# Two solving products of a chunked delta rule, contracted over 64 rows in place of 128

## The chip, the cores and the metric

The kernel runs on one core of one Trainium2 chip. The metric is the time of the whole program on the device in microseconds (us), the median of several executions; lower is better. Engines are named as the profile names them: PE is TensorE (matrix products; PEld is its loading of weights), DVE is VectorE, ACT is ScalarE, POOL is GpSimd, SP issues the transfers.

## What is computed

The program is a whole small model: a convolutional mixer, a state-space layer, a mixture of experts, a layer pair with the delta rule, and a second mixture of experts. The change touches only the delta rule, which runs in two layers, each over 16 sequences of 254 tokens with 8 heads of 64 features. The reference, cut to it:

```python
def delta_rule(q, k, v, beta):
    def step(W, inp):
        qt, kt, vt, bt = inp
        wk = jnp.einsum('bhde,bhe->bhd', W, kt)
        v_new = bt * (vt - wk)
        W = W + jnp.einsum('bhd,bhe->bhde', v_new, kt)
        out = jnp.einsum('bhde,bhe->bhd', W, qt)
        return (W, out)
    W0 = jnp.zeros((bsz, H, D, D), dtype=q.dtype)
    _, outs = jax.lax.scan(step, W0, (q, k, v, beta))
    return outs

def fast_ff(x, ln_g, ln_b, slow_w, out_w):
    h = layer_norm(x, ln_g, ln_b)
    qkvb = jnp.einsum('sbi,oi->sbo', h, slow_w).reshape(slen, bsz, H, 3 * D + 1)
    q, k, v, beta = jnp.split(qkvb, [D, 2 * D, 3 * D], axis=-1)
    q = jax.nn.softmax(q, axis=-1)
    k = jax.nn.softmax(k, axis=-1)
    beta = jax.nn.sigmoid(beta)
    attn = delta_rule(q, k, v, beta)
    o = jnp.einsum('sbd,od->sbo', attn.reshape(slen, bsz, H * D), out_w)
    return x + o
```

## The kernel before

The function `fast_weights` (one call for each of the two layers) does not scan token by token. A sequence is cut into two chunks of 127 tokens, called lanes (u is 0 or 1). Inside a chunk the new values of all tokens are the solution of a triangular system, one for each head: the program makes the matrix of the system, inverts its 32x32 blocks on the diagonal on DVE (`go_on`, lines 2182 and 2189), joins blocks to 64x64 inverses with products on PE, and then applies these.

The order of the work is written out by hand. Each engine runs `stage(b, ...)` once for every b; in a stage it prepares batch b (projections, softmax, transposes, the matrix), inverts blocks of batch b-1, and substitutes, that is solves and gives outputs, for batch b-2. There are 14 stages of each layer that do all three; two more at each end do a part. The stage of PE, in order, with the names and lines that matter here:

- `project` for k, beta and q (line 1764), `project_v(0)` (1775), `project_out` (1956), then `turn` of kb (1787, a transpose)
- `below_blocks` (1833): 32 products on 32x32 tiles, then `turn` of k
- `corner_blocks` (1849): 32 products on 32x32 tiles, which complete the 64x64 inverses in the tile `x_t`; then `turn` of k and of kb
- `solve_first(0)` (1863): for each head, the first 64 rows of the solution from the upper 64x64 inverse and the right-hand side `rhs`
- `sum_a(0)` (1802): the matrix for the batch that is being prepared, from pairs of 64-row products in the two row halves of the array
- `join_rest(0)` (1876): 64x64 products that carry the first 64 rows of the solution over to the other rows; DVE adds them to `rhs` (2147)
- `sum_a(1)` (1802), `solve_second(0)` (1888): the other 64 rows of the solution; `project_v(1)` (1775), `next_state` (1900), `first_outputs` (1926), `carry` (1911)
- the same solving steps for lane 1, `solve_first(1)`, `join_rest(1)`, `solve_second(1)`, with transposes of q and `sum_qk` (1818) between them, then `second_outputs` (1939, 1946) and `sum_qk` again

A last stage of a layer that only substitutes runs the solving steps one behind the other, with nothing between them.

`x_t` is cleared once at the start and then written in its four 32x32 blocks on the diagonal and in two more, one in each 64x64 half. So for the columns of one half, the 64 rows of the other half hold zeros, always. Before the change both solving products contract over all 128 rows, zeros included. ACT copies the solution out (2033). All products are in float32; the trace shows each as two MATMUL records, so the 8 products of one solving step stand as x16.

Of the kernel before, what the change touches and what calls it, by code (L numbers as in the profile page):

```python
# [36 lines left out]
NH, D = 8, 64  # L37
# [1505 lines left out]
def fast_weights(k, layer, weights, loaded, n_loaded):  # L1543
# [29 lines left out]
    with ExitStack() as ctx:  # L1573
        def sb(name, shape, dt=F32):
            return ctx.enter_context(nc.sbuf_tensor(f"{tag}_{name}", shape, dt))
# [26 lines left out]
        rhs = per("rhs", [128, NH, D])  # L1602
# [7 lines left out]
        x_t = sb("x_t", [128, LANES, 2, NP, 128])  # L1610
# [4 lines left out]
        bank = ctx.enter_context(nc.psum_tensor(f"{tag}_p", [128, 8, 512], F32))  # L1615
# [4 lines left out]
        half = lambda r: slice(64 * r, 64 * r + 64)  # L1620
# [5 lines left out]
        SOLVE, REST, OUT, PROJECT = 0, 1, 2, 1  # L1626
# [111 lines left out]
        def _(pe):  # L1738
# [5 lines left out]
            def settle():  # L1744


                pe.wait_ge(loaded, n_loaded)

            def stage(b, par, prepares, inverts, substitutes):
# [104 lines left out]
                def solve_first(u):  # L1854

                    if not substitutes:
                        return
                    settle()
                    if u == 0:
                        pe.wait_ge(s["corner_upper"], batches)  # L1860
                    pe.wait_ge(s["rhs"], upto[u])
                    for h in range(NH):
                        mm = pe.matmul(bank[half(0), SOLVE, h * D:(h + 1) * D], x_t[:, u, h % 2, h // 2, half(0)],
                                       rhs[u][:, h, :], start=True, stop=True, tile_position=(0, 0))
                    mm.then_inc(s["first_sum"], 1)

                def join_rest(u):
# [13 lines left out]
                def solve_second(u):  # L1881

                    if not substitutes:
                        return
                    settle()
                    pe.wait_ge(s["rest"], upto[u])
                    for h in range(NH):
                        mm = pe.matmul(bank[half(1), SOLVE, h * D:(h + 1) * D], x_t[:, u, h % 2, h // 2, half(1)],  # L1888
                                       rhs[u][:, h, :], start=True, stop=True, tile_position=(0, 64))
                    mm.then_inc(s["second_sum"], 1)  # L1890

                def next_state():
# [79 lines left out]
                turn("k", 1, k_rows[1], TURN_K[1], "rows_k", "shift_k", c + 2)  # L1972
                turn("kb", 1, kb_last, TURN_KB[1], "kb", "k_t", c + 1)
                solve_first(0)
                sum_a(0)
                join_rest(0)
                sum_a(1)
                solve_second(0)
                project_v(1)
                next_state()  # L1980
                first_outputs(0, NH)
                carry()
                turn("q", 0, q_rows[0], TURN_Q[0], "rows_q", "k_t", c + 2)
                solve_first(1)
                turn("q", 1, q_rows[1], TURN_Q[1], "rows_q", "a_t", c + 2)
                join_rest(1)
                sum_qk(0, 0)
                sum_qk(0, 1)
                solve_second(1)
                second_outputs()  # L1990
                sum_qk(1, 0)
# [507 lines left out]
```

## Time and profile before

| what | value |
|---|---|
| median of 3 runs (lowest, highest) | 2832.88 us (2831.8, 2836.68) |
| the profiled execution, its time | 2837.27 us |
| the profiled execution, its span from first to last instruction | 2835.2 us |
| PE busy | 2336.6 us, 82% of the span |
| DVE busy | 1906.0 us, 67% |
| ACT busy | 1225.4 us, 43% |
| mean granted clock of PE | 0.896 of full speed |

The profile comes from one execution; its own time lies 2.07 us above its span. The granted clock has two levels here, 1.00 (2.4 GHz) and 0.50 (1.2 GHz); a mean between them tells how long it stood at each. A matrix product's record runs from its start to its modelled end, and the next may start before it ends.

### The profile page before, as it was taken

How to read it: one execution, taken by the hardware profiler on the slowest of the kernel's cores; microseconds unless marked ns; L12 is line 12 of the kernel's file. 1: busy time of each engine (PE TensorE's matmuls, PEld its weight loads, DVE VectorE, ACT ScalarE, POOL GpSimd, SP SyncE). 2: the span in 40 equal slices, each digit the busy share in tenths (PEclk: the TensorE clock that was granted, in tenths of full speed). 3: DMA queues.
4: the chain of work that ended last, by engine and by line, in shares of the span. 5: the costliest groups of instructions: out<-in, count | busy, mean ns of one | idle time of the engine just before them, and what ended most of it. 6: DMA issues, size and time to landing. Idle time of an engine off the chain costs nothing. (4 is left out here: it accounts for less than half of the span.)

```text
span 2835.2 us, 42760 instructions
## 1 busy us (share of the span) xinstructions
PE 2336.6 (82%) x15946; PEld 1380.6 (49%) x15946; DVE 1906.0 (67%) x4350; ACT 1225.4 (43%) x2009; POOL 649.4 (23%) x612
## 2 busy tenths in 40 slices
PE   6757878777777999995989999879598999986698
PEld 2232333333233444433667777654377777764443
DVE  2346777777846777766888888713689888872332
ACT  4555555555543222243444444335244444433332
POOL 0004777777730000002122211100222121210000
PEclk9878999999888999997999889889799889988699
DMA  1000000000010000001232222210122222221000
GB/s 36 0 10 1 0 1 0 0 1 0 1 45 0 0 1 0 0 28 24 49 53 46 46 46 46 46 27 0 28 49 50 46 46 46 46 46 29 0 0 30
DMA packets 280814, 65.81 MB, mean 23 GB/s; under 512 B 272969, under 2 KB 274466, under 8 KB 280226
## 3 DMA queue, kind: packets, MB, share of 16 engines
q1 hardware_dynamic: 280610, 63.09, 11.2%
q8 instruction: 128, 2.10, 0.3%
q14 instruction: 76, 0.62, 0.1%
HBM read 44.20 MB, written 18.86 MB: 22 GB/s over the span
## 5 line engine op out<-in xcount | busy, mean ns | idle before, releaser
L999 POOL TENSOR_TENSOR ma_hc<-ma_state,ma_c 128x508 f32<-128x508 f32 x256 | 297.3, 1189 | 176.7 <-DVE ma_state L1099 117.6
L2182 DVE TENSOR_TENSOR fw_lane_x<-fw_lane_x,fw_lane_p 128x126 f32<-128x126 f32 (+22 forms) x992 | 299.0, 301 | 25.7
L2189 DVE TENSOR_TENSOR fw_lane_p<-fw_lane_a,fw_lane_x 128x126 f32<-128x126 f32 (+22 forms) x992 | 272.3, 274 | 33.0 <-DMA fw_lane_a<-fw_a_dram 7.5
L1099 DVE TENSOR_TENSOR_SCAN ma_state<-ma_da,ma_ps_dbx 128x510 f32<-128x510 f32 x176 | 204.0, 1201 | 81.6 <-issue 80.8
L847 PE MATMUL ma_ps_y<-ma_hc,const 128*128 128x508 f32 x480 | 229.4, 604 | 0.0
L1204 ACT ACTIVATE ex_sig<-ex_gate,ex_gate_scaled 128x508 f32<-128x508 f32 x128 | 87.5, 683 | 271.4 <-PE ex_gate L1174 271.4
L1764 PE MATMUL fw_p<-fw_w,xn 128*127 128x512 f32 (+1 forms) x384 | 143.0, 518 | 30.5 <-POOL fw_x_t L1711 21.0
L2033 ACT ACTIVATE fw_u_new<-fw_p 64x512 f32<-64x512 f32 x128 | 75.6, 591 | 213.9 <-PE fw_p L1888 176.5
L1707 POOL MEMSET fw_k_rows<- 128x512 f32 x4 | 2.1, 525 | 665.0 <-POOLq L81 665.0
L1723 POOL TENSOR_TENSOR fw_kb_first<-fw_k_rows,fw_kb_scale 127x512 f32<-127x512 f32 x32 | 33.4, 1043 | 499.4 <-DVE fw_kb_scale L2140 499.4
L847 PEld LDWEIGHTS ma_ps_y<-ma_hc,const 128*128 128x128 f32 x480 | 93.4, 197 | 102.2 <-issue 87.6
L1165 PE MATMUL ex_total<-ex_weighted,ex_down 128*128 128x508 f32 x256 | 130.7, 592 | 10.8 <-DVE ex_weighted L1229 10.8
L1218 DVE SCALAR_TENSOR_TENSOR ex_gelu<-ex_gate,ex_bias,ex_sig 128x508 f32<-128x508 f32 x128 | 95.6, 747 | 63.6 <-ACT ex_sig L1204 63.6
L1174 PE MATMUL ex_gate<-xn,ex_gate_up 128*128 128x508 f32 x256 | 131.8, 596 | 5.1 <-PEq L81 5.1
L1178 PE MATMUL ex_up<-xn,ex_gate_up 128*128 128x508 f32 x256 | 130.8, 593 | 0.0
L1729 POOL TENSOR_TENSOR fw_q_rows<-fw_q_rows,fw_total_q 127x512 f32<-127x512 f32 x64 | 66.8, 1044 | 257.6 <-DVE fw_total_q L2134 257.4
L965 ACT ACTIVATE ma_da<-ma_dt,ma_a 128x508 f32<-128x508 f32 x176 | 115.2, 708 | 6.8 <-DVE ma_dt L1049 6.7
L1086 DVE TENSOR_TENSOR ma_ps_dbx<-ma_ps_b,ma_dtx 128x508 f32<-128x508 f32 x176 | 112.0, 683 | 6.0 <-PE ma_ps_b L821 5.3
L2007 ACT ACTIVATE fw_k_rows<-fw_k_rows 127x512 f32<-127x512 f32 x64 | 40.3, 630 | 172.4 <-DVE fw_k_rows L2122 172.4
L2064 ACT ACTIVATE fw_below<-fw_p 32x512 f32<-32x512 f32 x64 | 37.6, 588 | 176.2 <-PE fw_p L1833 175.9
L826 PE MATMUL ma_ps_c<-ma_bc,select 128*128 128x508 bf16 x128 | 52.8, 413 | 73.2 <-ACT ma_c L948 45.7
L2147 DVE TENSOR_TENSOR fw_rhs<-fw_rhs,fw_p 64x512 f32<-64x512 f32 x64 | 44.3, 692 | 100.0 <-PE fw_p L1876 99.9
(319 smaller groups left out, 5212.6 us busy)
## 6 DMA issues: line engine op xcount, KB each, us to landing
fw_lane_a<-fw_a_dram SPq DMA_DIRECT2D x64, 256.0 KB, 3.8
fw_a_dram<-fw_a_t SPq DMA_DIRECT2D x128, 64.0 KB, 1.9
fw_x_dram<-fw_lane_x SPq DMA_DIRECT2D x64, 128.0 KB, 2.9
fw_x_rows<-fw_x_dram SPq DMA_DIRECT2D x128, 64.0 KB, 2.2
fw_x_t<-fw_x_dram SPq DMA_DIRECT2D x128, 64.0 KB, 2.2
x_in<-in_x SPq DMA_DIRECT2D x4, 512.0 KB
ex_gate_up<-in_gate_up SPq DMA_DIRECT2D x1, 2048.0 KB
out<-h SPq DMA_DIRECT2D x1, 2032.0 KB, 6.2
```

The lines of the kernel that those rows point to most:

```text
L847: pe.matmul(y_sum[h][:, 0:W2], k.ident, hc[(2 * n + h) % 8][:, :], start=False, stop=n == DS - 1).then_inc(s["y_add"], 2 if n - 1 in PAIRE ...
L965: act.activation(dst[:, :, 1:L + 1], two(dt[u][h][:, :]), ACT.Exp, scale=a[:, h, n:n + 1]).then_inc(s["da"], 1)
L999: pool.tensor_tensor(two(hc[m % 8][:, :]), state[m % 4][:, :, 1:L + 1], two(c_kept[n % 4][:, :]), ALU.mult).then_inc(s["hc"], 1)
L1086: dve.tensor_tensor(dbx[h][:, :, 1:L + 1], two(b_all[:, 0:W2]), two(dtx[u][h][:, :]), ALU.mult).then_inc(s["dbx"], 1)
L1099: dve.tensor_tensor_scan(line(state[m % 4][:, :, :]), line(decay), line(driven), 0.0, ALU.mult, ALU.add).then_inc(s["scan"], 1)
L1165: pe.matmul(total[:, 0:W2], down[:, e, j, :], weighted[n % 2][:, :], start=False, stop=n == NHF - 1).then_inc(s["downed"], 1)
L1174: pe.matmul(gate[j][:, 0:W2], gate_up[:, e, j * H:(j + 1) * H], x, start=True, stop=True).then_inc(s["gated"], 1)
L1178: pe.matmul(up[j][:, 0:W2], gate_up[:, e, I0 + j * H:I0 + (j + 1) * H], x, start=True, stop=True).then_inc(s["upped"], 1)
L1218: dve.scalar_tensor_tensor(gelu[j][:, :], gate[j][:, 0:W2], bias[:, e, j:j + 1], sig[j][:, :], ALU.add, ALU.mult).then_inc(s["gelu"], 1)
L1764: pe.matmul(bank[0:C, bk, u * NH:u * NH + n] if name == "beta" else bank[0:C, bk, 0:n], chunk_of(b, u), w[:, at:at + n], start=True, stop= ...
L2182: dve.tensor_tensor(below, below, p, ALU.add).then_inc(inverted[j], 1)
L2189: dve.tensor_tensor(p, lane_a[1 - par][:, j:j + 1, j + 1:BLOCK].to_broadcast(shape), lane_x[1 - par][:, 0:shape[1], j:j + 1].to_broadcast( ...
```

## The change

The contraction of the two solving products is cut from all 128 rows to the 64 rows of their own half, and the second one's tile position goes from row 0 to row 64, to stand where its operands are. The column position, the outputs, the number of products, the waits and the signals are the same.

```diff
 def solve_first(u):
                     for h in range(NH):
-                        mm = pe.matmul(bank[half(0), SOLVE, h * D:(h + 1) * D], x_t[:, u, h % 2, h // 2, half(0)],
-                                       rhs[u][:, h, :], start=True, stop=True, tile_position=(0, 0))
+                        mm = pe.matmul(bank[half(0), SOLVE, h * D:(h + 1) * D], x_t[half(0), u, h % 2, h // 2, half(0)],
+                                       rhs[u][half(0), h, :], start=True, stop=True, tile_position=(0, 0))
...
 def solve_second(u):
                     for h in range(NH):
-                        mm = pe.matmul(bank[half(1), SOLVE, h * D:(h + 1) * D], x_t[:, u, h % 2, h // 2, half(1)],
-                                       rhs[u][:, h, :], start=True, stop=True, tile_position=(0, 64))
+                        mm = pe.matmul(bank[half(1), SOLVE, h * D:(h + 1) * D], x_t[half(1), u, h % 2, h // 2, half(1)],
+                                       rhs[u][half(1), h, :], start=True, stop=True, tile_position=(64, 64))
```

`half(r)` is the slice of rows (or columns) 64r to 64r + 63. The list of instructions of every engine, with operations, output shapes and order, is the same before and after: the change moves none.

## Rows read from the trace of the kernel before

**Rows 1.** Both layers: us, busy PE PEld DVE ACT POOL (count), granted clock, DMA.

```profile
1340.00:1893.00 553.00, 486.75 (x6199) 386.21 (x6200) 441.88 (x1349) 233.61 (x406) 95.13 (x98) 0.89 0.25 44
2040.00:2603.00 563.00, 490.17 (x6236) 388.72 (x6234) 451.30 (x1366) 234.42 (x407) 95.42 (x99) 0.89 0.25 45
```

**Rows 2.** Single stages, from one start of `below_blocks` to the next, columns of rows 1.

```profile
1421.20:1454.00 32.80, 29.29 (x400) 22.80 (x400) 29.68 (x91) 15.27 (x27) 6.80 (x7) 1.00 0.27 49
1623.40:1657.70 34.30, 31.74 (x402) 25.23 (x403) 29.74 (x91) 15.68 (x27) 6.79 (x7) 0.90 0.28 50
1657.70:1691.50 33.80, 31.72 (x400) 25.16 (x401) 29.66 (x91) 15.62 (x27) 6.80 (x7) 0.90 0.25 47
2365.20:2400.40 35.20, 33.19 (x400) 26.58 (x400) 29.64 (x91) 15.62 (x27) 6.79 (x7) 0.85 0.26 46
```

**Rows 3.** Timeline of PE in one stage: start, us, line, shapes, count.

```profile
1657.67 1.29 PE L1833 MATMUL fw_p<-fw_x_turned,fw_a_t 32*32 32x32 f32 x64 [0.87 <-issue]
1660.32 1.92 PE L1849 MATMUL fw_p<-fw_x_t,fw_below 32*32 32x32 f32 x64 [0.31 <-ACT fw_below L2064]
1663.08 1.06 PE L1787 MATMUL fw_p<-const,fw_kb_last 128*128 128x128 f32 x4
1664.07 1.77 PE L1863 MATMUL fw_p<-fw_rhs,fw_x_t 128*64 128x64 f32 x16
1665.76 1.16 PE L1802 MATMUL fw_p<-fw_k_t_first,fw_kb_t 64*128 64x128 f32 x16
1666.85 1.14 PE L1876 MATMUL fw_p<-fw_u_new,fw_a_t 64*64 64x64 f32 x16
1667.93 1.16 PE L1802 MATMUL fw_p<-fw_k_t_last,fw_kb_t 64*128 64x128 f32 x16
1669.02 1.15 PE L1888 MATMUL fw_p<-fw_rhs,fw_x_t 128*64 128x64 f32 x16
1670.09 1.13 PE L1775 MATMUL fw_p<-fw_w,xn 128*127 128x512 f32 x2
1671.15 0.69 PE L1900 MATMUL fw_p<-fw_u_new,fw_kb_first 128*64 128x64 f32 x16
```

**Rows 4.** Windows in that stage and in a closing stage, columns of rows 1.

```profile
1654.00:1658.60 4.60, 3.06 (x71) 2.36 (x71) 3.22 (x10) 0.00 (x0) 2.04 (x2) 1.00 0.72 112
1658.60:1665.40 6.80, 6.49 (x105) 5.66 (x99) 6.53 (x21) 5.83 (x11) 3.09 (x3) 0.50 0.03 6
1665.50:1671.70 6.20, 6.20 (x90) 4.99 (x90) 4.80 (x15) 3.40 (x5) 0.67 (x1) 1.00 0.00 0
1825.90:1842.90 17.00, 11.17 (x178) 9.47 (x178) 9.23 (x31) 4.13 (x7) 0.00 (x0) 0.50 0.14 22
1843.00:1850.60 7.60, 5.08 (x74) 4.33 (x73) 3.87 (x13) 2.54 (x5) 0.00 (x0) 1.00 0.01 2
```

**Rows 5.** Timeline of PE in that closing stage.

```profile
1833.96 1.94 PE L1863 MATMUL fw_p<-fw_rhs,fw_x_t 128*64 128x64 f32 x16 [0.72 <-issue]
1836.63 1.94 PE L1876 MATMUL fw_p<-fw_u_new,fw_a_t 64*64 64x64 f32 x16 [0.73 <-issue]
1839.44 1.94 PE L1888 MATMUL fw_p<-fw_rhs,fw_x_t 128*64 128x64 f32 x16 [0.88 <-DVE fw_rhs L2147]
1841.31 1.92 PE L1775 MATMUL fw_p<-fw_w,xn 128*127 128x512 f32 x2
```

**Rows 6.** Lines 1863, 1876 and 1888: ns of one MATMUL, min/median/max.

```profile
L1863 PE MATMUL fw_p<-fw_rhs,fw_x_t x1024: 221/222/369, 1358.5 to 2588.4; 128*64 128x64 f32 x171
L1876 PE MATMUL fw_p<-fw_u_new,fw_a_t x1024: 218/218/337, 1362.1 to 2590.3; 64*64 64x64 f32 x171
L1888 PE MATMUL fw_p<-fw_rhs,fw_x_t x1024: 222/222/340, 1364.3 to 2592.3; 128*64 128x64 f32 x171
```

**Rows 7.** Timeline: `sum_a(0)` of another stage, all of it at 1.2 GHz.

```profile
2066.04 2.08 PE L1802 MATMUL fw_p<-fw_k_t_first,fw_kb_t 64*128 64x128 f32 x16
```

**Rows 8.** What DVE waited for: us in total, times, longest.

```profile
DVE fw_rhs L2147 <- PE fw_p L1876: 99.9, 61, 10.4
```

## The prediction

> **What bounds the kernel now.** I read the time by stretches first. Each of the two delta-rule layers lasts some 555 us, and PE works 486.75 of 553.00 us in one and 490.17 of 563.00 us in the other, more than DVE (441.88 and 451.30) [rows 1]. Then single stages: PE has about 31.7 us of work in 34, and runs it in the written order, so what PE takes longer for moves everything behind it; DVE, with 29.7 us, hangs on PE inside the stage, since its addition to `rhs` waits for `join_rest` [rows 2, 8].
>
> The same rows show what makes one stage longer than another. The one with a granted clock of 1.00 lasts 32.80 us, two with 0.90 last 34.30 and 33.80 us, one with 0.85 lasts 35.20 us; the number of PE's records is the same within three [rows 2]. So a part of most stages runs at 1.2 GHz. Both layers have a mean of 0.89 [rows 1]: 2 x 0.11 of 1116 us, 246 us in all, or 7.7 us for each of 32 stages.
>
> Where this part lies is told by windows and timeline together. Before 1658.6 PE stood idle for some time (3.06 us of work in 4.60) and then ran the 32-row products of `below_blocks`; there the clock fell. From 1658.6 to 1665.4 it stood at 0.50 all the time, and from 1665.5 on at 1.00 [rows 4]. What PE did in the low part: transposes over 128 rows, the 32-row products of `corner_blocks`, and from 1664.07 on `solve_first(0)`, over 128 rows [rows 3]. So the rise came while the very products ran that the change narrows. A closing stage shows the other side: there `solve_first`, over 128 rows, stood between 32-row and 64-row products and waits, and the clock was low for 17 us, through `join_rest` (64 rows); it was back by 1843, after `solve_second` and `project_v(1)`, both over 128 rows, had followed each other [rows 4, 5].
>
> **The change part by part.** *The products themselves.* One record of `solve_first` or `solve_second`, over 128 rows, takes 222 ns in the median; one of `join_rest`, which is already 64x64, takes 218 ns [rows 6]. In the stage, 16 records span 1.15 us against 1.14 [rows 3]. There are 1024/16 = 64 groups for each of the two lines, so half the rows are worth between nothing and 128 x 0.01 = 1.3 us. I take nothing: PE streams as many columns as before. The tile at row 64, column 64 does not occur in this trace as a 64x64 product; the nearest row is `sum_a`, whose pairs use both row halves, and its 16 records of twice the columns go by in 1.16 us [rows 3], so I see no price there. No wait, signal, transfer or instruction is added or moved; what ACT and DVE do is the same.
>
> *The clock.* Here I expect the whole effect. After the change, what follows the fall is: 32-row products, transposes, then `solve_first(0)` over 64 rows, `sum_a(0)`, `join_rest(0)`, `sum_a(1)`, `solve_second(0)`, each of them made of 64-row products (in `sum_a` pairs of them share the array), and only then `project_v(1)` and `next_state` over 128 rows [rows 3]. I read rows 4 and 5 so: the clock came back when PE worked for a while over 128 rows, and not over narrower ones. The low part should then run on from 1665.4 to about `project_v(1)`, which stood at 1670.09.
>
> The price for one stage, from groups that ran wholly at 1.2 GHz less the same at 2.4 GHz: the three sixteenths of `solve_first(0)` that still lay behind the rise, 0.15 us; `sum_a` twice, 2 x (2.08 - 1.16) = 1.84 [rows 3, 7]; `join_rest(0)` 1.94 - 1.14 = 0.80; `solve_second(0)` 1.94 - 1.15 = 0.79; `project_v(1)` 1.92 - 1.13 = 0.79 [rows 3, 5]. That is 4.37 us. Nothing lies beside it that could hide it: from 1665.5 to 1671.7 PE worked 6.20 of 6.20 us [rows 4]. DVE doesn't hide it either: its two additions to `rhs` come after `join_rest`, so DVE is late by the same, and with it the masks and the next softmax. What is late next is the next batch's projections, thus the whole next stage.
>
> Bounds: from below, the stage at 0.85 against those at 0.90 gives what more low time has cost as a whole: it had 2 x 0.15 x 35.20 = 10.6 us of it against 6.8, and was 35.20 - 34.05 = 1.15 us longer [rows 2], 0.31 us for each low us. The low part grows by 6.2 + 4.4 = 10.6 us, so 3.2 us. From above, if the clock comes back only behind `next_state`: 0.69 us of work more [rows 3], at most doubled, so 5.0. I take 4.3, near the sum by groups, because the rows of these very instructions carry it.
>
> How often: the mean of 0.89 says that the low part is the rule in the stages, and it need not fall in each. I count all 28 full stages, since a longer stage gives no reason to skip it. The four closing stages that substitute alone (two in each layer) are low over most of their solving steps already; I give each 1.6 us, one solving group more at the low clock with its second one after [rows 5]. Sum: 28 x 4.3 + 4 x 1.6 = 126.8 us.
>
> *A rule against this reading.* In the low stretch PE was busy for 6.49 of 6.80 us, and still stood at 1.2 GHz [rows 4]. The Trainium skill, in "TensorE: Matmul & The Clock Gate", Part 1 on the HAM clock gate, says that the gate follows how busy PE has been of late. By that rule the narrower products, which keep PE busy as long as before, would leave the clock alone and the sum at 0, 2837 us; by the rows it is 127 us more. The trace doesn't bear the rule out in its plain sense, busy time; it could still be that products on few rows count as less busy, which is my reading.
>
> **The rivals.** (1) *The clock rises where it did.* If time at work is what counts, or 64 rows are as good as 128, nothing changes: the profiled execution's 2837, a median of 2833. For it: the records' lengths stay. Against it: busy stretches at 1.2 GHz [rows 4], and `join_rest` at 1.2 GHz from 1836.63 with no rise behind it [rows 5].
>
> (2) *The clock comes back inside the pairs of `sum_a`*, where two 64-row products fill the array together. Then the low part ends a few us later, as it did in the stage at 2365.20, which was 1.15 us longer than its like [rows 2]: 28 x 1.15 = 32 us, so 2865. Against it: these pairs are followed by `join_rest` and `solve_second`, which fill half the rows, and have gaps at each change of shape.
>
> (3) *The low part runs on to lane 1* and reaches `solve_first(1)` and the transposes of q. Then about as many groups more at the low clock, some 2 us a stage: 28 x 6.3 + 6 = 182, so 3015. Against it: `project_v(1)`, `next_state`, `first_outputs` and `carry` stand there, all over 128 rows.
>
> (4) *Faster.* A 64-row product leaves the other half of the rows free, and the neighbour's first or last record on that half could run beside it, as the pairs of `sum_a` do: 16 records of 128 columns in 1.16 us, where 16 of 64 columns on one tile take 1.15 [rows 3]. That hides one record at each group, about 1.16/16 = 0.07 us, and at 128 groups 9 us: 2824. It decides only if the clock stays as it is. Against it: `join_rest`, 64x64, stands between the same neighbours and its group goes to the next one in 1667.93 - 1666.85 = 1.08 us, `solve_second` in 1670.09 - 1669.02 = 1.07 [rows 3].
>
> **How the numbers follow.** Chances: the forecast 0.68, rival (1) 0.12, (2) 0.12, (3) 0.05, (4) 0.03. The sum is made against the profiled execution: 2837.27 + 126.8 = 2964; its time lies 4.4 us above the median of the runs, so I predict a median of 2960 us. The forecast's own range is 28 x 3.2 + 0 = 90 to 28 x 5.0 + 4 x 3.4 = 154 more, that is 2922 to 2987. A range that takes in rival (2) and leaves out (1), (3) and (4), 2 in 10, is 2855 to 2995. A measurement tells this kernel from no change beyond about 0.2%, 6 us: faster 0.03, same 0.12, slower 0.85.
>
> **What would show it.** Right: a mean granted clock of both layers near 0.78 in place of 0.89 (246 + 28 x 10.6 = 543 low us of 1243); in a full stage one low stretch of some 17 us in place of 6.8, from `below_blocks` to `project_v(1)` or `next_state`; full stages of some 38.4 us; and the median record of `join_rest(0)` and `sum_a` in lane 0 at its low length, with lane 1 as it was. Wrong on the clock: stages of 33 to 34 us with 0.90. Wrong on the size: low stretches of 17 us, but stages longer by less than 3 us, which would mean that waits which I don't see took it up, or that many stages miss the fall altogether since the longer stages shift it. Wrong on the products: the records of lines 1863 and 1888 at full clock longer than 222 ns, or their groups further apart than 1.08 us.

## The result and the profile after

The kernel with the change takes 2940.94 us (median of 4 runs, 2937.18 to 2957.23) against 2834.39 us (4 runs, 2831.8 to 2836.68): a ratio of 1.0381 with a 95% interval of 1.0354 to 1.0407, slower by 106.5 us. The profiled execution after is the longest of its four, 2957.23 us with a span of 2955.2; against the profiled one of before it is 120.0 us longer, and the accounts below are made between these two.

First the windows: whole layers and their last two stages, after and then before. Columns here and in all windows below: stretch, us, busy PE PEld DVE ACT POOL (count), granted clock, DMA share, GB/s.

```profile
1292.50:1957.00 664.50, 583.65 (x6400) 460.30 (x6400) 475.82 (x1440) 249.22 (x432) 108.49 (x112) 0.79 0.22 39
2060.90:2716.80 655.90, 571.83 (x6400) 450.44 (x6400) 475.43 (x1439) 248.41 (x432) 108.51 (x112) 0.80 0.22 40
1885.30:1957.00 71.70, 53.73 (x598) 44.24 (x598) 18.76 (x63) 15.71 (x28) 0.00 (x0) 0.62 0.09 14
```

```profile
1292.20:1895.40 603.20, 519.02 (x6400) 409.26 (x6400) 476.15 (x1440) 249.50 (x432) 108.64 (x112) 0.88 0.24 43
1997.30:2597.00 599.70, 516.26 (x6400) 406.30 (x6400) 475.68 (x1439) 249.54 (x432) 108.66 (x112) 0.88 0.24 44
1828.10:1895.40 67.30, 46.33 (x598) 38.69 (x598) 18.75 (x62) 15.71 (x28) 0.00 (x0) 0.71 0.09 14
```

The reader is to see that the two layers grew by 61.3 and 56.2 us, 117.5 of the 120.0, with the same 6400 records of PE in each; that DVE, ACT and POOL have the busy time that they had; and that PE alone, with its weight loads (PEld), has more: 120 us over both layers. The same instructions ran for longer.

What answers to [rows 1] and [rows 2]: both layers, and two stages that follow each other.

```profile
1340.00:1951.00 611.00, 547.78 (x6192) 434.54 (x6192) 441.79 (x1349) 233.07 (x406) 94.98 (x98) 0.79 0.22 40
2105.50:2719.00 613.50, 544.98 (x6232) 431.50 (x6232) 447.40 (x1365) 233.33 (x407) 95.00 (x98) 0.80 0.22 41
1662.10:1701.30 39.20, 36.70 (x400) 28.91 (x401) 29.65 (x91) 15.49 (x27) 6.78 (x7) 0.78 0.24 42
1701.30:1733.90 32.60, 29.26 (x400) 22.77 (x400) 29.65 (x91) 15.27 (x27) 6.79 (x7) 1.00 0.27 50
...
1665.90:1683.00 17.10, 17.10 (x126) 13.92 (x126) 13.61 (x41) 8.15 (x14) 2.70 (x3) 0.50 0.10 17
```

The clock of the layers fell from 0.89 to 0.79 and 0.80. The two stages stand for two kinds: 39.2 us with a clock of 0.78, and 32.6 us with 1.00, the first with 36.70 us of PE's work, the second with 29.26 for the same 400 records. The last row answers to [rows 4]: the low part of the first stage lasts from 1665.9 to 1683.0, at 0.50 throughout, and PE has not a moment's rest in it, 17.10 of 17.10 us.

The timeline of PE in that stage answers to [rows 3] (start, us, line, shapes, count):

```profile
1662.06 1.20 PE L1833 MATMUL fw_p<-fw_x_turned,fw_a_t 32*32 32x32 f32 x64 [0.55 <-issue]
...
1664.71 1.20 PE L1849 MATMUL fw_p<-fw_x_t,fw_below 32*32 32x32 f32 x64 [0.86 <-DVE r L2171]
1665.90 1.08 PE L1787 MATMUL fw_p<-const,fw_k_rows 128*128 128x128 f32 x4
1666.80 1.11 PE L1787 MATMUL fw_p<-const,fw_kb_last 128*128 128x128 f32 x4
1667.84 1.97 PE L1863 MATMUL fw_p<-fw_rhs,fw_x_t 64*64 64x64 f32 x16
1669.74 2.08 PE L1802 MATMUL fw_p<-fw_k_t_first,fw_kb_t 64*128 64x128 f32 x16
1671.74 1.96 PE L1876 MATMUL fw_p<-fw_u_new,fw_a_t 64*64 64x64 f32 x16
1673.64 2.08 PE L1802 MATMUL fw_p<-fw_k_t_last,fw_kb_t 64*128 64x128 f32 x16
1675.64 1.96 PE L1888 MATMUL fw_p<-fw_rhs,fw_x_t 64*64 64x64 f32 x16
1677.54 2.07 PE L1775 MATMUL fw_p<-fw_w,xn 128*127 128x512 f32 x2
1679.54 1.12 PE L1900 MATMUL fw_p<-fw_u_new,fw_kb_first 128*64 128x64 f32 x16
1680.45 1.92 PE L1926 MATMUL fw_p<-fw_qk,fw_u_new 128*64 128x128 f32 x16
1682.30 1.46 PE L1911 MATMUL fw_p<-fw_state,fw_k_t_last 128*127 128x128 f32 x8
...
1706.62 1.14 PE L1863 MATMUL fw_p<-fw_rhs,fw_x_t 64*64 64x64 f32 x16
```

All groups from `solve_first(0)` to `first_outputs` (line 1926) run at 1.2 GHz, the last three of them over 128 rows, and the clock comes back inside `carry` (line 1911). So it is in the other stages: in none of those with a low part does the clock come back in the 64-row groups, in one it does in `next_state`, in all others in `first_outputs` or `carry`. The last row is of the next stage: the same narrow products take 1.14 us there, at a clock that never fell. One more thing has moved: `below_blocks` and `corner_blocks`, which in [rows 3] took 1.29 and 1.92 us, take 1.20 each. In this stage the fall comes later, behind `corner_blocks`.

The records of the narrowed lines (ns of one, min/median/max) answer to [rows 6], and the last row to [rows 8] (us in total, times, longest):

```profile
L1863 PE MATMUL fw_p<-fw_rhs,fw_x_t x1024: 218/218/367, 1359.1 to 2704.1; 64*64 64x64 f32 x171
L1888 PE MATMUL fw_p<-fw_rhs,fw_x_t x1024: 218/218/363, 1366.9 to 2708.7; 64*64 64x64 f32 x171
...
DVE fw_rhs L2147 <- PE fw_p L1876: 213.3, 57, 12.9
```

At full clock a 64-row product takes 218 ns where the 128-row one took 222. DVE's wait for `join_rest` grew from 99.9 to 213.3 us: the lateness of PE shows up there, and not as work of DVE.

Counted over all 28 full stages (start of `below_blocks` to the next): before, their sum is 951.6 us, 34.0 on average; 18 are low for 6.8 us, six for 3.4, one for 10.2, and three not at all, these 32.6 to 32.8 us long. In 20 of the 25 with a low part the clock comes back inside `solve_first(0)`, in the other five in the two groups behind it. After, 21 stages have the fall (low for 17.1 us in eleven of them, 20.5 in nine, 13.7 in one) and take 39.5 on average, and 7 (three in the first layer, four in the second) have none and take 32.8: 1059.1 us in all, 107.5 more. The last two stages of the first layer, 71.7 against 67.3 us, add 4.4, and those of the second 66.8 - 62.5 = 4.3.

### The profile page after: what moved, and what is told of

It reads as the page before. It is cut to its first block and busy times, and to the rows that moved or that the text cites. A ratio compares the mean times of both kernels' runs of the same rounds, so it can differ in the third digit from the quotient of the medians.

```text
span 2955.2 us, 42760 instructions
## 1 busy us (share of the span) xinstructions
PE 2459.3 (83%) x15946; PEld 1476.4 (50%) x15946; DVE 1905.2 (64%) x4350; ACT 1224.1 (41%) x2009; POOL 648.5 (22%) x612
## 5 line engine op out<-in xcount | busy, mean ns | idle before, releaser
L2147 DVE TENSOR_TENSOR fw_rhs<-fw_rhs,fw_p 64x512 f32<-64x512 f32 x64 | 44.2, 691 | 213.5 <-PE fw_p L1876 213.3
L1013 POOL TENSOR_TENSOR ma_da<-ma_b_kept,ma_dtx 128x508 f32<-128x508 f32 x80 | 99.3, 1264 | 46.6 <-ACT ma_b_kept L955 46.6
```

The costliest lines, as they stand in the source:

```text
L1013: pool.tensor_tensor(da[h][(n + 2) % 4][:, :, 1:L + 1], two(kept[:, :]), two(dtx[u][h][:, :]), ALU.mult).then_inc(s["made"], 1)
```

## Experiments

Theory, as it stands in the prediction: the clock, once it has fallen at the 32-row products, comes back behind work over 128 rows and not behind narrower work that keeps PE as busy. Rivals: that it goes by how busy PE is, whatever the rows; that each product adds its own small price; that the new tile position costs something. In all experiments the comparison is with the kernel before on the same chip (its median there was 2834.8 to 2838.4).

**One product at a time.** `first_only` narrows `solve_first` alone, `second_only` narrows `solve_second` alone.

```diff
@@ solve_first @@
-                        mm = pe.matmul(bank[half(0), SOLVE, h * D:(h + 1) * D], x_t[:, u, h % 2, h // 2, half(0)],
-                                       rhs[u][:, h, :], start=True, stop=True, tile_position=(0, 0))
+                        mm = pe.matmul(bank[half(0), SOLVE, h * D:(h + 1) * D], x_t[half(0), u, h % 2, h // 2, half(0)],
+                                       rhs[u][half(0), h, :], start=True, stop=True, tile_position=(0, 0))
```

> Only solve_first is narrowed to 64 rows; solve_second keeps 128. Theory (clock): solve_first no longer lets the clock rise; it stays at 1.2 GHz through sum_a(0), join_rest(0) and sum_a(1), and comes back only in or behind solve_second(0), which is over 128 rows again. So most of the loss, 60 to 80 of the 107 us: 2894 to 2914, low stretches of some 13 us in place of 6.8 (before) and 17 to 20 (after), mean clock of the layers near 0.82. Rival (the narrow products themselves cost, each the same): half the loss, 2887, with low stretches of 6.8 us. Rival (busy time alone sets the clock): 2834, no change.

```diff
@@ solve_second @@
-                        mm = pe.matmul(bank[half(1), SOLVE, h * D:(h + 1) * D], x_t[:, u, h % 2, h // 2, half(1)],
-                                       rhs[u][:, h, :], start=True, stop=True, tile_position=(0, 64))
+                        mm = pe.matmul(bank[half(1), SOLVE, h * D:(h + 1) * D], x_t[half(1), u, h % 2, h // 2, half(1)],
+                                       rhs[u][half(1), h, :], start=True, stop=True, tile_position=(64, 64))
```

> Only solve_second is narrowed, at tile row 64, column 64; solve_first keeps 128 rows. Theory (clock): the clock rises in solve_first as before the change, so nearly nothing is lost: 2834 to 2848, stages of 33 to 34.5 us, mean clock of the layers 0.88 to 0.89; a little may be lost in the closing stages. Rival (the narrow products themselves cost, each the same, or the tile at row 64 does): half the loss or more, 2887 and above.

Measured: `first_only` 2940.82 us, ratio 1.038 (1.0358 to 1.0402), as slow as the whole change; `second_only` 2849.52, ratio 1.0057 (1.0036 to 1.0079). A full stage and its low part in `first_only`, then PE's timeline at the end of that low part:

```profile
1683.20:1720.80 37.60, 35.03 (x400) 27.97 (x401) 29.67 (x91) 15.61 (x27) 6.78 (x7) 0.82 0.24 43
1686.40:1700.10 13.70, 13.70 (x129) 11.81 (x123) 10.38 (x29) 7.00 (x12) 3.17 (x4) 0.50 0.01 2
```

```profile
1697.01 1.97 PE L1888 MATMUL fw_p<-fw_rhs,fw_x_t 128*64 128x64 f32 x16
1698.90 1.68 PE L1775 MATMUL fw_p<-fw_w,xn 128*127 128x512 f32 x2
1700.51 0.69 PE L1900 MATMUL fw_p<-fw_u_new,fw_kb_first 128*64 128x64 f32 x16
```

With `solve_second` over 128 rows again, the clock comes back inside `project_v(1)`, right behind it, and the low part is 13.7 us where it was 17.1. In all 24 full stages with a low part the clock comes back in one of these two, in 4 inside `solve_second(0)` and in 20 inside `project_v(1)`. That is the step that the theory expected. The time missed its expectation (2894 to 2914), and the stages point to the reason: a stage with a low part takes 37.7 us in the mean and not 39.5, but 24 of the 28 have one where the whole change has 21. In the profiled executions the first outweighs the second, 1035 against 1059 us for the full stages; but that of `first_only` is the fastest of its four and that of the change the slowest of its four, and in the medians the two are equal.

In `second_only` the full stages sum to what they were (475.3 us in the first layer against 475.0), and its timeline shows the clock coming back about where it did before, here at the end of the 128-row `solve_first(0)`; `sum_a(0)` and the narrow `solve_second(0)` behind it are fast. The window is the last two stages of the first layer.

```profile
1697.32 1.97 PE L1863 MATMUL fw_p<-fw_rhs,fw_x_t 128*64 128x64 f32 x16
1699.22 1.18 PE L1802 MATMUL fw_p<-fw_k_t_first,fw_kb_t 64*128 64x128 f32 x16
...
1702.50 1.14 PE L1888 MATMUL fw_p<-fw_rhs,fw_x_t 64*64 64x64 f32 x16
```

```profile
1827.70:1898.80 71.10, 51.93 (x598) 42.81 (x598) 18.77 (x62) 15.71 (x28) 0.00 (x0) 0.65 0.08 13
```

Both lines have the same number of products, and one of them costs 106 us, the other 15. A price of each product, or of the tile position at row 64 and column 64, which only `solve_second` has, can't give that: what counts is which of the two stands where the clock used to come back. What `second_only` loses, which puts it 1.5 us above its expected range, lies outside the full stages: the last two stages of the first layer take 71.1 us at a clock of 0.65, where before they took 67.3 at 0.71, and those of the second are some 6 us longer, together 10 of the 13.5 us between the profiled executions.

**Half of one product.** `first_half_heads` narrows `solve_first` for heads 0 to 3 and leaves heads 4 to 7 over 128 rows.

```diff
-                        mm = pe.matmul(bank[half(0), SOLVE, h * D:(h + 1) * D], x_t[:, u, h % 2, h // 2, half(0)],
-                                       rhs[u][:, h, :], start=True, stop=True, tile_position=(0, 0))
+                        mm = pe.matmul(bank[half(0), SOLVE, h * D:(h + 1) * D], x_t[half(0) if h < 4 else slice(0, 128), u, h % 2, h // 2, half(0)],
+                                       rhs[u][half(0) if h < 4 else slice(0, 128), h, :], start=True, stop=True, tile_position=(0, 0))
```

> solve_first is narrowed for heads 0 to 3 alone; heads 4 to 7 and solve_second keep 128 rows. The shape of the products now changes inside the group, 64 times in the program, some 0.1 us each by the gap between groups of different shape: 6 us. Theory (the clock comes back once enough of the work is over 128 rows): the loss is not in proportion; the clock comes back in or just behind solve_first as before, 2838 to 2860. Rival (each narrow product costs its share): half of the 106 us that first_only lost, and 6 us: 2885 to 2900.

Measured: 2901.08 us, ratio 1.0226 (1.0194 to 1.0259). The number falls where the rival of a price for each product put it (2885 to 2900), and the theory's number (2838 to 2860) missed. The stages don't bear the rival out, though: they are not all longer by half as much, but of kinds. Two of them:

```profile
1675.00:1712.80 37.80, 35.23 (x403) 28.34 (x405) 29.71 (x91) 15.66 (x27) 6.78 (x7) 0.82 0.23 43
1783.60:1818.60 35.00, 32.21 (x402) 25.53 (x403) 29.66 (x91) 15.61 (x27) 6.79 (x7) 0.90 0.25 47
```

Twelve of the 28 have a long low part (13.7 us, one 17.1), nine have 6.8 us as before, two 10.2, and five none. In four of the stages with 6.8 us half the heads over 128 rows bring the clock back inside `solve_first(0)`, where it mostly came back before, in the other five a group or two later (as in the second one above, at 1793.7, as `join_rest(0)` begins), and in the stages with 13.7 us it is not back until `solve_second(0)` or just behind it. So half the work over 128 rows is sometimes enough and sometimes not; what decides it was not found.

**Work put into the gaps.** If rows count, then work over 128 rows that nothing needs should make the changed kernel faster. `narrow_filled` adds to the changed kernel one product ahead of `below_blocks` and one behind `corner_blocks`; nothing reads their results.

```diff
+                def filler(n):
+
+                    if not substitutes:
+                        return
+                    pe.wait_ge(s["out_t"], outputs_before)
+                    pe.matmul(bank[:, BELOW, 0:n], w_out[:, 0, :], w[:, 0:n], start=True, stop=True)
...
+                filler(512)
                 below_blocks()
                 turn("k", 0, k_rows[0], TURN_K[0], "rows_k", "shift_k", c + 1)
                 corner_blocks()
+                filler(512)
```

> Both products narrowed as in the change, and two products more in each stage that substitutes, of 512 columns over 128 rows, whose results nothing reads: one ahead of below_blocks, where PE waited for DVE, one behind corner_blocks. Each is 0.86 us of PE work at 2.4 GHz: 32 stages x 2 x 0.86 = 55 us of work added. Theory (clock): the work over 128 rows brings the clock back before the solving products or keeps it from falling: faster than the changed kernel in spite of the work added, 2840 to 2875, mean clock of the layers above 0.88. Rival (the narrow products cost): the same loss, and the added work on top where nothing hides it: 2941 to 2996. Rival (busy time alone sets the clock): the second filler adds its 0.86 us a stage, 2941 to 2970, since PE was busy there already.

The rival that speaks against this is that any work in these gaps would do. `narrow_filled_32rows` has the same two products at the same places with the same 512 columns, over 32 rows:

```diff
-                    pe.matmul(bank[:, BELOW, 0:n], w_out[:, 0, :], w[:, 0:n], start=True, stop=True)
+                    pe.matmul(bank[:, BELOW, 0:n], w_out[0:32, 0, :], w[0:32, 0:n], start=True, stop=True)
```

> The same kernel as narrow_filled (2868.9), both fillers of the same 512 columns at the same places, but over 32 rows in place of 128; nothing reads their results. Theory (the rows that the products fill): fillers on 32 rows do not bring the clock back, so the loss of the change stays and up to 55 us of added work come on top: 2940 to 3010, mean clock of the whole span 0.86 or less. Rival (busy time alone sets the clock): PE is busy as long as in narrow_filled, so 2860 to 2885, clock 0.90.

Measured: over 128 rows 2868.88 us, ratio 1.012 (1.0089 to 1.015), 72 us faster than the changed kernel without them. Over 32 rows 3050.63 us, ratio 1.0757 (1.0725 to 1.0789), 110 us slower than without them. Two stages of `narrow_filled` and PE's timeline in the second:

```profile
1632.80:1666.10 33.30, 30.76 (x407) 23.48 (x408) 29.93 (x91) 15.40 (x27) 6.80 (x7) 1.00 0.27 51
1666.10:1700.60 34.50, 32.38 (x407) 24.32 (x408) 29.78 (x92) 15.51 (x27) 6.80 (x7) 0.95 0.26 48
```

```profile
1669.72 1.97 PE L1965 MATMUL fw_p<-fw_w,fw_w_out 128*128 128x512 f32 x2
1671.49 1.06 PE L1787 MATMUL fw_p<-const,fw_k_rows 128*128 128x128 f32 x4
1672.34 1.06 PE L1787 MATMUL fw_p<-const,fw_kb_last 128*128 128x128 f32 x4
1673.33 1.14 PE L1863 MATMUL fw_p<-fw_rhs,fw_x_t 64*64 64x64 f32 x16
```

And of `narrow_filled_32rows`:

```profile
1679.70:1720.40 40.70, 38.75 (x407) 29.18 (x406) 29.81 (x92) 15.66 (x27) 6.79 (x7) 0.79 0.24 42
```

```profile
1683.39 1.81 PE L1965 MATMUL fw_p<-fw_w,fw_w_out 32*128 32x512 f32 x2
1685.13 1.11 PE L1787 MATMUL fw_p<-const,fw_k_rows 128*128 128x128 f32 x4
1686.04 1.06 PE L1787 MATMUL fw_p<-const,fw_kb_last 128*128 128x128 f32 x4
1687.03 1.97 PE L1863 MATMUL fw_p<-fw_rhs,fw_x_t 64*64 64x64 f32 x16
...
1696.73 2.07 PE L1775 MATMUL fw_p<-fw_w,xn 128*127 128x512 f32 x2
```

The rows of the two timelines stand for the same instructions in the same order. Behind the filler of 128 rows and the two groups of transposes the clock is back before `solve_first(0)`, which is narrow and takes 1.14 us; behind the filler of 32 rows it is not back until after `project_v(1)`, though PE is busy for 17.10 of the 17.10 us of that low part. This is the cleanest pair of the study: the same columns at the same places, apart by 182 us. The 32-row run lies above its expected range (2940 to 3010): all 28 full stages have the fall, where the theory had kept the share of 21, and 7 more at 39.5 - 32.8 us are 47 us. Not all of its 110 us over the changed kernel is the clock's: the two products are work as well.

`narrow_filled` itself has 12 full stages with no fall, 14 that are low for 3.4 us, one for 6.8 and one for 20.5. This last one speaks against a simple reading:

```profile
1557.60:1599.60 42.00, 39.95 (x406) 30.70 (x408) 30.05 (x91) 15.63 (x27) 6.79 (x7) 0.76 0.21 39
```

The clock fell there at 1560.6, while `corner_blocks` still ran, and the 128-row filler and the two transposes behind it (from 1561.84 to 1565.6) did not bring it back; in the stage of the timeline above it fell at 1669.9, just behind `corner_blocks`, and they did. So such work does not bring the clock back wherever it stands. The full stages of `narrow_filled` sum to 963.4 us, 11.8 more than before; the rest of its loss against before lies outside them (from the last start of `below_blocks` in the first layer to the first in the second it is 201.0 against 195.4 us) and was not taken apart.

**Moving work over 128 rows to the low part.** `narrow_v_moved` puts `project_v(0)`, which has 128 rows and stood ahead of `project_out`, behind the first `turn` of k in the changed kernel.

```diff
-                project_v(0)
                 project_out()
                 turn("kb", 0, kb_first[b % 3], TURN_KB[0], "kb", "beta_exp", b + 1)
                 below_blocks()
                 turn("k", 0, k_rows[0], TURN_K[0], "rows_k", "shift_k", c + 1)
+                project_v(0)
                 corner_blocks()
```

> Both products narrowed as in the change, and project_v(0), 0.96 us of work over 128 rows and 512 columns, is moved from before the transpose of kb to between the first transpose of k and corner_blocks; no work is added. Theory (clock): this work over 128 rows now stands in the stretch where the clock is low, and in part of the stages it comes back earlier or does not fall: 2870 to 2910. The move itself could cost 0.3 to 0.96 us a stage, 10 to 30 us, if nothing hides it, and is in that range. Rival (the narrow products cost): 2941, or up to 2970 with the price of the move.

Measured: 2891.35 us, ratio 1.0176 (1.0125 to 1.0226), in the expected range (its four runs scatter from 2870.12 to 2911.22, and the profiled one is the longest), and again stages of two kinds: nine with a low part of 20.5 or 23.9 us, 19 with one of 3.4 us or none:

```profile
1746.60:1788.80 42.20, 39.43 (x403) 31.03 (x405) 29.73 (x91) 15.77 (x27) 6.79 (x7) 0.72 0.22 39
1788.80:1821.50 32.70, 29.26 (x402) 22.68 (x403) 29.70 (x91) 15.29 (x27) 6.80 (x7) 1.00 0.27 50
```

No work was added here, and 50 us of the 106 came back. Moving the work ends the fall in some stages and lengthens it in others.

**A version that has no fall at all.** If the fall itself is what 128-row work ahead of it prevents, the kernel before should gain as well. `wide_fill_384` adds to the kernel before a filler of 384 columns ahead of `below_blocks` and one of 64 behind `corner_blocks`. `wide_v_behind_below` moves `project_v(0)` to just behind `below_blocks`, and adds nothing. `wide_v_moved_fill` does that and adds one filler of 512 columns ahead of `below_blocks`; `narrow_v_moved_fill` makes these same two edits to the changed kernel.

```diff
-                project_v(0)
                 project_out()
                 turn("kb", 0, kb_first[b % 3], TURN_KB[0], "kb", "beta_exp", b + 1)
+                filler(512)
                 below_blocks()
+                project_v(0)
                 turn("k", 0, k_rows[0], TURN_K[0], "rows_k", "shift_k", c + 1)
```

> The kernel before the change, with a product of 384 columns over 128 rows ahead of below_blocks (where PE waits 0.87 us for DVE in the stage shown) and one of 64 columns behind corner_blocks, whose results nothing reads. Theory (clock): in part of the stages the clock no longer falls, or falls for 3.4 us in place of 6.8; a stage without a fall was 1.2 us shorter than one with 6.8 us, so 10 to 30 us less: 2805 to 2825. Rival (the added work costs what it takes, 0.65 and 0.1 us a stage, less what the wait hides): 2835 to 2855.

> The kernel before the change with project_v(0) behind below_blocks and no product added. Theory (clock): work over 128 rows stands between below_blocks and corner_blocks, but less of it stands ahead of below_blocks, so the clock still falls in part of the stages, for less time: 2815 to 2840, between wide_v_moved_fill and before. Rival (the filler alone does it): 2834 or more, low stretches of 6.8 us in most stages.

> The kernel before the change, with project_v(0) moved from ahead of the transpose of kb to just behind below_blocks, and a product of 512 columns over 128 rows ahead of below_blocks, whose result nothing reads. Theory (clock): work over 128 rows stands on both sides of below_blocks, so in most stages the clock does not fall or falls for 3.4 us: 2800 to 2825. Rival (the move and the added work cost): project_v(0) no longer fills time that PE has to wait anyway, 0.5 us a stage and more, 2835 to 2865.

> Both solving products narrowed as in the change, with the two edits of wide_v_moved_fill (project_v(0) behind below_blocks, a product of 512 columns over 128 rows ahead of it), where 28 of 28 full stages had no fall and lasted 33.00 us. Theory (clock alone): where the clock does not fall, nothing waits for the solving products to bring it back, and the narrow products cost nothing of their own: 2808 to 2830, full stages 33.0 us; the closing stages may lose a few us. Rival (the narrow products or the tile at row 64 cost something themselves): the loss of the change, or a part of it, comes on top of 2814: 2850 to 2920.

| kernel | us | ratio to before | interval |
|---|---|---|---|
| `wide_fill_384` | 2826.09 | 0.9966 | 0.995 to 0.9981 |
| `wide_v_behind_below` | 2847.79 | 1.0027 | 1.0015 to 1.0039 |
| `wide_v_moved_fill` | 2814.04 | 0.9926 | 0.9903 to 0.9949 |
| `narrow_v_moved_fill` | 2822.86 | 0.9954 | 0.994 to 0.9968 |

A stage of `wide_v_moved_fill`, one of `narrow_v_moved_fill`, and PE's timeline in the latter:

```profile
1650.00:1683.00 33.00, 30.00 (x403) 23.01 (x402) 29.59 (x91) 15.27 (x27) 6.79 (x7) 1.00 0.26 50
```

```profile
1650.80:1683.80 33.00, 30.01 (x405) 23.00 (x405) 30.04 (x92) 15.28 (x27) 6.79 (x7) 1.00 0.27 50
```

```profile
1656.10 1.14 PE L1863 MATMUL fw_p<-fw_rhs,fw_x_t 64*64 64x64 f32 x16
```

In both kernels the clock stays at 1.00 through all 28 full stages, but for the end of each layer's last one, where the low part of the closing stages begins, and they take 33.0 us (their sums agree within 1 us), though one has the wide products and the other the narrow ones. That separates the two sides of the change: where the clock does not fall, narrow and wide cost the same, and what the change loses in the full stages is the clock's. The first pair of traces agrees: the three stages before that had no fall took 32.6 to 32.8 us, the seven after 32.6 to 33.0. `wide_v_moved_fill` is the fastest kernel of the study, 0.74% faster than before and 127 us faster than the change. Its narrow twin is 8.8 us behind it in the medians; their profiled executions differ by 3.5 us, and the rest was not settled.

`wide_v_behind_below` missed: it was expected at 2815 to 2840 and is slightly slower than before. Its stages show that the move alone does not remove the fall; 22 of 28 still have one, of 3.4 to 10.2 us, such as this stage:

```profile
1727.00:1763.00 36.00, 33.40 (x402) 26.28 (x403) 29.74 (x91) 15.76 (x27) 6.79 (x7) 0.86 0.25 45
```

So the gain of `wide_v_moved_fill` needs the filler. Whether the filler would be enough without the move was tried with 384 and 64 columns only (`wide_fill_384`, just above its expected 2805 to 2825): some falls remain there, its full stages take 32.8 to 35.3 us.

## Why the prediction held, and where it missed

*The products themselves, 0 us.* Borne out. At full clock a record takes 218 ns for 222, a group 1.14 us for 1.15, and with the clock held up the two kernels' full stages are equal (`wide_v_moved_fill` and `narrow_v_moved_fill`).

*The clock, the mechanism.* Borne out, and shown by runs rather than argued: the low part runs on through the narrow groups (17.1 us in place of 6.8); with `solve_second` over 128 rows it ends right behind that, in `project_v(1)`, and not in `carry` (`first_only`); work over 128 rows takes it away and the same columns over 32 rows make it worse (`narrow_filled` against `narrow_filled_32rows`). The Trainium skill's rule in "TensorE: Matmul & The Clock Gate", Part 1 on the HAM clock gate, that the gate follows how busy PE has been of late, is not what this trace shows if busy means busy time: PE was busy for 17.10 of 17.10 us at 0.50, and a fully busy engine should have had its clock back. The measurement decides: at the same places, with the same columns and an engine as busy, 128 rows brought the clock back and 32 did not. How the chip takes the rows into account can't be read from here. Rows and the share of the array that a product covers are not separated either: a narrowed product has 64 rows by 64 columns of weights in place of 128 by 64, a filler 32 by 128 in place of 128 by 128, so in each pair of runs both went down together. It isn't the operands' content alone: in the wide products the other 64 rows multiply by zeros, and the clock came back behind them all the same.

*The price of a stage, 4.3 us with bounds of 3.2 to 5.0.* Too low, the upper bound too: a stage with the fall is 5.5 us longer than the mean stage before (39.5 against 34.0). Part of this is length: the eleven stages that are low for 17.1 us, as forecast, take 39.1 us in the mean, the nine with 20.5 take 40.1. The rest is size. The working ended the low part at `project_v(1)`, and put the other bound behind `next_state`. In the timeline it ran through both and all of `first_outputs`: `project_v(1)` 2.07 - 1.13 = 0.94, `next_state` 1.12 - 0.69 = 0.43 and `first_outputs`, at 1.92 us and 1.05 in the stage without the fall, 0.87 us. Against that stood 0.8 us for `below_blocks` and `corner_blocks`, which in this stage ran ahead of the fall. The lower bound, 0.31 us for each low microsecond, was of no use: against the stage of 33.80 us in [rows 2], this one is 5.4 us longer for 10.3 us more of low clock, 0.52 for each.

*How often, 28 of 28.* This is the step that was wrong in kind: "a longer stage gives no reason to skip it". Seven stages have no fall, and are shorter than the mean before by 1.2 us each. The rows of before could have warned: [rows 2] show a stage at 1.00, and three of the 28 had no fall there either. The prediction's last part had named this as a way in which the size could be wrong, and then not priced it. Together: 21 x 5.5 - 7 x 1.2 = 107 us, as measured, where 28 x 4.3 = 120 stood. The two misses took opposite sides, so that the sum came out nearer than its terms. Which stages skip the fall, and why, stays open: the runs show that it changes with each edit (4 of 28 stages are without one in `first_only`, 5 in `first_half_heads`, none in `narrow_filled_32rows`).

*The closing stages, 6.4 us.* Measured 4.4 + 4.3 = 8.7. In the first of them the groups run as [rows 5] have them, at 1.94 us each; the clock of the last two stages of the first layer went from 0.71 to 0.62. In `second_only`, where one product alone is narrow, these stages lose some 10 us, so the term does not add up from the products.

*The sum.* 126.8 us were forecast for the profiled execution and 120.0 measured; 2960 for the median and 2940.94 measured, inside the forecast's own range of 2922 to 2987. For the medians the change is worth 106.5 us, not 127, and the profiled execution flatters the sum, being the longest of its four. In the first of these sums the terms are 107.5 for the full stages, 8.7 for the closing ones, and 3.8 that the prediction had nowhere; half of it lies in the feed-forward part behind the first layer, 103.9 against 101.9 us.

*The signs.* The clock of the layers was to be near 0.78 and is 0.79 and 0.80: 2 x 0.21 x 611.0 + 2 x 0.20 x 613.5 = 502 low us where 543 were forecast. The stage of some 38.4 us is 39.5 or 32.8. One sign was badly put: the median record of `join_rest` in lane 0 can't be seen in a row of a line that holds both lanes, and that median stayed at 218 ns; the timeline shows the groups, 1.96 us in the low stages.

*The rivals.* No change, and a return of the clock inside `sum_a`: both refuted by the timeline, and the second by all 21 stages with a low part. The low part running on to lane 1, 3015: refuted for the change, but close to what `narrow_filled_32rows` became, at 3050.63, though there the low parts are as long as after the change, 17.1 or 20.5 us in most stages, and it is that every full stage has one. Faster, by neighbours that overlap: no trace of it; `narrow_v_moved_fill`, where the clock stays up, is not faster than its wide twin.

## What to carry to other kernels

Before a product is narrowed to the rows that hold data, look at the granted clock in its stage: if it falls there, note what PE was doing when it rose again, because a product padded with zeros to 128 rows may be what brings it back, and here it cost 222 ns where the narrow one cost 218. Where waits and 32-row products let the clock fall in most stages, a 128-row product in a gap of PE can be worth more than it takes; one of them and a moved projection gave 0.74%. And ask of every stage whether it has the fall at all, since a price for each stage, multiplied by their number, leaves that out.

## What was not expected of the hardware

Two added products in each stage made the changed kernel 72 us faster over 128 rows, and 110 us slower over 32, at the same places with the same columns. What is narrowed and what the clock costs don't go in proportion: half the heads of one product gave neither no loss nor half the loss in every stage, but a mixture of stages with low parts from none to 17.1 us. And the stages aren't alike even in a regular program: in `narrow_v_moved` stages of 42.2 and 32.7 us stand next to each other.
